# Row groups of a deformable convolution: when each is projected, and where SyncE issues them

## The edit

Each row group gets a fixed step. At the first band of a pair group 1 is made, at the second groups 2 and 3, then 4, 5, 6, 7, and at the last band group 0 of the next pair. The wait that lets `turn_result` use the bank of the projection moves from group `z_need(2)`, which is 4, to group 5. SyncE issues the first group of a step between the shifted rows of the offset convolution (`offset_window`) and those of the first convolution (`conv_window`), and the second where it was, behind the store of the offsets. A wait in `spread_blocks` holds a group until the one two before it has landed.

```diff
+Z_TURN = 5
+
+def z_made(g):
+    q, b = divmod(g, BANDS)
+    ahead = {0: (1,), 1: (2, 3), 2: (4,), 3: (5,), 4: (6,), 5: (7,), 6: (ZGROUPS,)}[b]
+    made = [(q + j // ZGROUPS, j % ZGROUPS) for j in ahead if q + j // ZGROUPS < PAIRS]
+    return [(0, 0)] + made if g == 0 else made
 
-        def z_groups(g):
-            b = g % BANDS
-            return range(z_need(b - 1) if b else 0, z_need(b))
 
 # SyncE
             def spread_blocks(m, part):
                 at = ZG * (m % ZSLOTS)
+                if m >= 3:
+                    sp.wait_ge(z_ld[m % 2], z_landed(m - 2, m % 2))
                 if m >= ZSLOTS:
                     sp.wait_ge(s["v_pe"], UNITS * QUADS * (z_last_step(m - ZSLOTS) + 1))
...
                     offset_window(BANDS * q + b + 3)
+                fresh = [] if g1 is None else z_made(g1)
+                for part in fresh[0:1]:
+                    projected(*part)
                 if 0 <= n + 1 < BANDS * PAIRS:
                     conv_window(n + 1)
...
-                fresh = [] if g1 is None else list(z_groups(g1))
-                if fresh:
-                    projected(g1 // BANDS, fresh[0])
                 if g2 is not None:
                     sp.wait_ge(s["om_v"], g2 + 1)
                     sp.dma_start(om_d[g2], ...).then_inc(s["om_st"], 16)
-                for j in fresh[1:]:
-                    projected(g1 // BANDS, j)
+                for part in fresh[1:]:
+                    projected(*part)
 
 # TensorE
-                if q and j == z_need(2):
+                if q and j == Z_TURN:
                     pe.wait_ge(s["ysb_a"], 2 * q)
...
-                pe.wait_ge(s["z_a"], ZGROUPS * (q + 1) + (z_need(2) if q + 1 < PAIRS else 0))
+                pe.wait_ge(s["z_a"], ZGROUPS * (q + 1) + (Z_TURN if q + 1 < PAIRS else 0))
...
-                            for j in z_groups(g1)[Z_AT.index(h):Z_AT.index(h) + 1]:
-                                project(g1 // BANDS, j)
+                            for part in z_made(g1)[Z_AT.index(h):Z_AT.index(h) + 1]:
+                                project(*part)
 # ScalarE: the same replacement for the copy out of PSUM
```

More of the change, by code:

```diff
@@ L929, in _ @@
                         if h in Z_OUT_AT:
-                            for j in z_groups(g1)[Z_OUT_AT.index(h):Z_OUT_AT.index(h) + 1]:
-                                projected(g1 // BANDS, j)
+                            for part in z_made(g1)[Z_OUT_AT.index(h):Z_OUT_AT.index(h) + 1]:
+                                projected(*part)
                     if h == 3:
```

## The computation

```python
x = x + dynamic_conv3x3(groupnorm(x), kernels_from(mean(x)))   # L0
x = x + deformable_conv3x3(groupnorm(x), w_off, b_off, w, ...)  # L1

# the deformable part, on 32 images of 64 x 56 x 56:
om = conv3x3(xn, w_off) + b_off                # 27 channels
dy, dx, m = om[:, :9], om[:, 9:18], sigmoid(om[:, 18:])
sampled = bilinear(xn, y + ky + dy, x + kx + dx) * m   # 9 taps a pixel
y = einsum('nckhw,ock->nohw', sampled, w) + b
y = relu(batchnorm(y, gamma, beta))
```

## Baseline

| what | before |
|---|---|
| median of 3 runs | 1729.32 us (1725.56 to 1820.87) |
| the profiled execution: its time | 1722.51 us |
| the profiled execution: span of its slowest core | 1720.7 us |
| TensorE busy (matmuls) | 1487.4 us, 86% |
| VectorE busy | 1330.2 us, 77% |
| ScalarE busy | 1256.5 us, 73% |
| GpSimd busy | 788.5 us, 46% |
| DMA engines busy, hardware queue | 39.1% of 16 engines' span |
| granted TensorE clock, mean of this core | 0.953 |

### Its profile

How to read it: one execution, slowest core, us unless ns; L and a number is a source line. 1 busy time by engine, 2 the same in 40 slices (tenths; PEclk the granted TensorE clock), 3 DMA queues, 4 the chain that set the end, 5 groups by cost and what they waited for, 6 DMA issues and landing times. The chain is left out here.

```text
span 1720.7 us, 90384 instructions; the slowest of 8 cores (1693.1 to 1720.7 us)
## 1 busy us (share of the span) xinstructions
PE 1487.4 (86%) x39590; PEld 1120.9 (65%) x39590; DVE 1330.2 (77%) x2187; ACT 1256.5 (73%) x2168; POOL 788.5 (46%) x714
## 2 busy tenths in 40 slices
PE   3779989899898999899888998989898999987783
PEld 2347767667676767676666766767676766766662
DVE  6648877787778788887778887888888777877676
ACT  4378867787777878787777877778787867766653
POOL 8264544444444444544444454445445434433320
PEclk9889999999999999999999999999999999999896
DMA  5144343433434343343434334343433433443524
GB/s 160 39 114 124 105 111 104 124 88 98 126 100 121 100 133 95 107 119 93 120 102 129 87 107 127 97 120 104 135 91 102 128 87 92 110 113 96 139 62 130
DMA packets 145489, 186.55 MB, mean 108 GB/s; under 512 B 30908, under 2 KB 133820, under 8 KB 143040
## 3 DMA queue, kind: packets, MB, share of 16 engines
q1 hardware_dynamic: 145088, 180.68, 39.1%
HBM read 32.79 MB, written 49.60 MB: 48 GB/s over the span
## 5 line engine op out<-in xcount | busy, mean ns | idle before, releaser
L698 PE MATMUL Vs<-z,xw 128*28 128x160 f32 x16128 | 708.7, 311 | 120.7 <-DMA z<-zs 58.6
L698 PEld LDWEIGHTS Vs<-z,xw 128*28 128x28 f32 x16128 | 502.4, 110 | 217.4 <-issue 127.7
L1140 DVE TENSOR_TENSOR prod<-Vs,wy 128x480 f32<-128x480 f32 x672 | 430.1, 650 | 181.0 <-PE Vs L698 179.4
L894 ACT ACTIVATE dist<-Db 128x448 f32<-128x448 f32 (+1 forms) x560 | 281.0, 502 | 223.2 <-PE Db L672 220.5
L1152 DVE TENSOR_REDUCE yp<-prod 128x32 f32<-128x1440 f32 x224 | 370.3, 1653 | 7.7
L598 PE MATMUL Cv<-asp,dw 128*32 128x448 f16 x5040 | 347.8, 359 | 10.3 <-DVE xa L1075 4.1
L1369 POOL TENSOR_TENSOR bsp<-xn,bsp 64x896 f16<-64x896 f32 x128 | 239.0, 1867 | 181.2 <-ACT bsp L847 180.9
L902 ACT ACTIVATE xw<-dist 128x448 f32<-128x448 f32 (+1 forms) x560 | 302.7, 541 | 17.8
L1358 POOL TENSOR_TENSOR asp<-xn,asp 64x784 f16<-64x784 f32 x128 | 208.6, 1629 | 128.4 <-ACT asp L841 121.9
L1389 POOL TENSOR_TENSOR wy<-rel 128x360 f32<-128x360 f32 x112 | 88.4, 789 | 383.5 <-issue 319.5
L1379 POOL TENSOR_TENSOR oh<-om,oh 64x224 f16<-64x224 f32 x224 | 137.2, 612 | 192.6 <-ACT oh L870 179.0
(11 more groups left out here) (142 smaller groups left out, 1626.5 us busy)
## 6 DMA issues: line engine op xcount, KB each, us to landing
z<-zs SPq DMA_DIRECT2D x512, 63.0 KB, 2.4
bwin<-bsp SPq DMA_DIRECT2D x448, 66.0 KB, 2.1
awin<-asp SPq DMA_DIRECT2D x448, 58.0 KB, 2.0
xa<-in_x SPq DMA_DIRECT2D x16, 1568.0 KB, 8.7
x<-xn SPq DMA_DIRECT2D x64, 392.0 KB, 3.5
offsets<-om SPq DMA_DIRECT2D x112, 128.0 KB, 2.0
z<-zero SPq DMA_DIRECT2D x64, 63.0 KB, 2.2
z<-zs SPq DMA_DIRECT2D x100, 36.0 KB, 2.4
```

The source lines that it names most:

```text
L698: last = mm(dst.rearrange("p (g o k r) -> p g k r o", g=4, o=OWN, k=TROW)[:, :, k, :, :], xw[:, g % 2, m, BLK * r:BLK * r + BLK], z[:, :, ...
L894: f(dist[:, d % 3, :, :].rearrange("p a n -> p (a n)")[:, 0:n], Db[:, 0:n], ACT.Abs).then_inc(s["dist_a"], 1)
L1140: v.tensor_tensor(prod[:, n % 2, :, m * t:m * t + m].rearrange("p (g o) m -> p g o m", g=4), Vs[u % 4][:, 0:4 * OWN * m].rearrange("p (g o ...
```

## Measured

Change in run time: +1.8%.

The change made the kernel slower: 1758.49 us (median of 4 runs, 1752.12 to 1762.33) against 1728.66 us before (4 runs beside them). The ratio is 1.0175, with a 95% interval of 1.013 to 1.022: a loss of 1.3 to 2.2%, clear of the noise. The forecast was 1632 us.

What follows compares the result with a forecast made beforehand. TensorE was taken to bound the kernel, busy 1487.4 of 1720.7 us and idle only before the sampling. Removing 58.6 + 51.0 = 109.6 us from 1729.3 and giving back 12 made about 1632 us, between 1608 and 1668.

Steps and rivals of the forecast that it cites:

- the 109.6 us of waits: TensorE's idle time before the sampling: 58.6 us for the landing of z plus 51.0 us under "issue", all of which may go.
- those marked "issue": Before the sampling, 51.0 us of TensorE waits in 22 stalls labelled issue, taken as the same wait for z transfers.
- Groups 0 and 5 are made one step earlier: In the projection schedule: a band then needs at most the first group of the step before, landed before the next sampling.
- The sum: Whole kernel: 1729.3 us less 109.6 us of waits, plus 12 us given back, about 1632 us.
- The group is issued sooner: In SyncE's queue: the group is issued behind 2.42 us of shifted rows only, not another 2.92 us as well.
- give-back of 12 us: Allowance for waits behind, column weights (now 11.0 us) and offsets, as ScalarE and VectorE lose the pauses for catching up.
- The strongest way to slower: First convolution's shifted rows, then the offsets' store, late: 1.3 us in 112 sampling steps, 146 us lost against 110 won, 1766 us.

## Looking back

### Why the prediction was wrong

**The main cause of the measured outcome** is the new place of the row group in SyncE's program. SyncE issues in the order of its program, and the group waits for ScalarE's copy of this step's projection (236.2 us of such waits, 46.0 before) and then takes some 2.6 us to issue. Whatever stands behind leaves late: the load of the next pair's x (5.1 to 6.3 us after the step's first shifted rows before, 9.2 to 15.9 us now), for which VectorE then stood 123.9 us instead of 26.5, and the store that frees ScalarE's one chunk buffer, for which it stood 82.7 us instead of 2.2. Both run their programs in order, and TensorE waited for what came next on them: 76.4 us instead of 5.9 at the offset convolution, 55.0 us instead of 4.7 at the column offsets. With load and store put ahead of the group the kernel took 1636.22 us, with the whole order put back 1630.6 us, and with the new order alone on the old groups 1895.77 us (before: 1727 to 1730 us; the change: 1758.49 us). The Trainium skill (Perfetto Trace Analysis, "Tensor Engine Instruction (MATMUL, LD_WEIGHTS)") says that ScalarE, VectorE and GpSimd are strictly first in, first out. The trace agrees: VectorE had nothing running from 869.19 to 877.06, behind one load, while TensorE went on with the sampling and the projection until it reached the bank.

Point by point:

- *TensorE bounds the kernel and idles only before the sampling, and the 109.6 us of waits there are waits for row groups, those marked "issue" too.* Right in the main. With the groups alone made one per step, these waits fell to 23.7 us, and in the change the idle time before the sampling fell from 120.7 to 29.5 us. It was not the only gap: TensorE also stood 21.7 us in 34 waits at the turn of the offsets.
- *Groups 0 and 5 are made one step earlier; a band then needs at most the first group of the step before, and this lands in time.* Groups 3 and 4 are made one step earlier as well. The rest is right: in the change no wait is put down to the landing of a group, and 8.1 us in 6 waits before the sampling name no cause.
- *The sum, 1729.3 - 109.6 + 12 = 1632 us.* With the groups one per step in the old issue order the kernel took 1630.6 us, but partly by luck. Its slowest core was 90.6 us shorter than before; only 60.9 us of this was idle time of TensorE, and 29.7 us was busy time, on which the sum had nothing. That goes with a higher granted clock, 0.971 to 0.978 on the profiled cores against 0.953 to 0.963. So the sum put too much on idle time, and shorter busy time made up for it.
- *The group is issued sooner, and this costs nothing but a give-back of 12 us for the waits behind.* This is the step that failed. The 12 us was set by the wait for the column weights, and the idle time before the offset convolution and the column offsets came to 149.1 us where it had been 17.9, 131.2 us more. The prediction followed the transfer that moved forward. Of those that moved back it weighed only the shifted rows and the store of the offsets; the load of x and the store of the chunk, which stand behind the group as well, and who waits for them, it put at nothing.
- *The strongest way to slower is that the shifted rows come late, which gives 1766 us.* The right place, the wrong transfers. TensorE waited 5.0 us for these rows in the change and 5.1 us before, and with load and store ahead of the group and the shifted rows still behind it the kernel took 1636.22 us. That 1766 us came near the measured 1758.49 us is chance.

How the two delays share the loss, as ratios to the kernel before (the change: 1.0175): with the load of x alone put ahead of the group 0.9897 (1711.41 us), with the store alone put ahead 0.9868 (1706.46 us), with both 0.9456 (1636.22 us). The single gains are 0.028 and 0.031, together 0.059, where both at once bring 0.072. The difference of 0.013 is hardly more than the intervals of some 0.006 of each ratio allow. The waits point the same way: with x in time ScalarE's wait for the store grew from 82.7 to 97.2 us, and with the store in time TensorE's at the offset convolution from 76.4 to 82.6 us, so while one stall remains, part of the time won from the other may be lost again. It is not settled why the new order costs more on the old groups (ratio 1.097) than on the new ones (1.0175 / 0.9433 = 1.079). That the wait for the copy, and not only the 2.6 us of issuing the group, makes the two transfers late was read from the traces and not tested by itself; in the stalled step shown it was 0.64 us against 2.57 us of issuing. The change's added wait in `spread_blocks` is also in the kernel that took 1630.6 us, so it does not cause the loss.

### What to carry to other kernels

Before a blocking wait moves forward in an issuing engine's program, list every transfer that ends up behind it and who waits for each: a large load whose data is not used for another pair, or a store that only frees a buffer, may be the tight one, since an engine that runs in order stops for it. Put what is ready early (loads and stores with old dependencies) ahead of what waits for this step's result. And time the two halves of a two-part change apart: here one was worth 5.7%, and the other took it all back and 1.75% more.

### What the runs showed of the hardware

A stall of TensorE can cost more than its length. After the stall of 4.84 us that ended at 881.82 the granted clock was at its lower level, 0.50 of full speed or 1.2 GHz, for the next stretch (columns: stretch, its length, busy us of the five engines, PEclk, DMA share, GB/s):

```profile
877.00:882.00 5.00, 0.18 (x8) 0.21 (x12) 4.90 (x8) 0.83 (x2) 0.25 (x1) 0.96 0.41 101
882.00:885.00 3.00, 3.00 (x68) 2.80 (x64) 2.97 (x7) 1.98 (x4) 0.54 (x1) 0.50 0.45 73
885.00:890.00 5.00, 5.00 (x140) 4.00 (x136) 4.97 (x8) 2.80 (x6) 1.94 (x4) 1.00 0.24 54
```

In these 3 us TensorE was busy throughout, so a count of idle time misses the loss. A shorter stall can do it too: in the kernel before, 3.27 us of idle time ended at 935.96 and the clock of 936 to 939 was 0.58; yet after 3.32 us of idle time that ended at 893.83 in the same kernel it stayed at 1.00, from 894 to 900. The Trainium skill (TensorE: Matmul & The Clock Gate, "Part 1: The HAM clock gate (the "warmup" mystery)") tells of a gate with these two levels that depends on how busy the array has been. The rows agree in the levels and in the fall behind a stall; that 3.27 us brought it once and 3.32 us did not is left open. Over the runs the mean clock moved with the stalls and not with the density of the work: 0.913 to 0.922 with the new order alone, 0.936 to 0.947 in the change, 0.953 to 0.963 before, 0.971 to 0.978 with the groups alone, where TensorE was busiest (89% of the span, as with load and store ahead of the group, at 0.971 to 0.975).
